# A ViT tower with experts on one Trainium2 core: where the expert weights lie, when they are loaded, and which engine splits them

## Chip, cores, metric

One core of a Trainium2 chip (trn2). The metric is device time in microseconds (us) of one execution, the median of three runs. A profiled execution with its trace stands beside them.

## The reference, cut to what matters

Sixteen images of 3x256x256 become 256 rows of 256 numbers each (grey value, Scharr edges), with a class row in front. Then one attention with 16 heads and a window of 128, one causal attention with rotary positions and 4 key heads, and a mixture of 8 experts, of which each row takes two:

```python
edge = sqrt(square(conv(gray(x), scharr))).sum(1) / 2
h = concat([cls_tok, edge]);  h = h + attn(layernorm(h), W_qkv, W_out)
h = h + ffn(layernorm(h), ...)
# in ffn: x = x + causal attention of rmsnorm(x, ln1_w); h = rmsnorm(x, ln2_w)
topw, topi = top_k(softmax(h @ gate_w.T), 2)
for e in range(8):
    g = silu(h @ w13[e, :512].T) * (h @ w13[e, 512:].T)
    out = out + (g @ w2[e].T) * wfull[:, e:e + 1]
```

The class row is the same for all images and is computed once.

## The kernel before

The program has two halves with a bridge between them. The first half goes over the images two at a time (slots 0 and 1, eight iterations). Each image has two passes of attention (a = 0 and 1), 32 in all. A pass goes over eight pairs of heads: `s0` to `s7` compute scores for the row maxima, VectorE reduces them, `mt0` to `mt3` turn the maxima of four heads each (a quad) and ScalarE copies them to `mT` (L814), from where SP sends them as rows into the stacked queries `qst` (L583, 4 KB for each quad); `st0` to `st7` compute the turned scores (TensorE, L1106 to L1109), ScalarE takes the exponential (L832), `pv0` to `pv3` multiply with the values (L1082). Between the pairs stand the other steps of other images: `o1`/`o2` (the outputs are turned, L1094), `n1`/`n2` (divided by their sums, VectorE, L1489 to L1499), `tr_o2` (turned, L1011, copied by ScalarE, L814), `out2` (projection, L1029), `sum3` (residual and statistics, L1584 to L1592, with the root on GpSimd, L681), `xn` (L1598), `tr_x`, `lgt` (L1160), `choose` (L1605 on), `rank`, `drank`, `scatter`. In `scatter` GpSimd writes each row to its two experts' regions of `hs` in HBM by indirect DMA (L734).

The order of all of this is written out by hand: the lists FIRST, BODY (a loop) and LAST name steps, and each engine goes through the same list and does its own share of each step (`go_through`). So a step's place in the list fixes its place on every engine's queue, and on SP's, which issues the transfers. LAST ends with the last pass of image 15, `run(None, (1, 1, 1), ...)`, into which LAST_BACK mixes the steps of image 14, and then with a tail: the steps of image 15 one behind another.

The expert half needs, for each of 8 experts, `w13` scaled by `ln2_w` and split into a high and a low part: `w13h` (ScalarE, L870, the high part, 2 steps of 128x1024 for each expert) and `w13l` (VectorE, L1664, scaled weights less the high part, in place of the loaded weights). The loaded weights go to `w13l`, 1 MB for each expert (L601). In LAST_BACK's last place the step `weights` issues all eight loads, behind waits for the last scatter and the residual of slot 0. `split0` to `split5` stand in the tail between the steps of image 15; experts 6 and 7 follow on VectorE behind the zero rows' positions (L1684 to L1689). Then VectorE makes the list of tiles (L1693 to L1714), which SP reads to load the tiles of rows (L631). GpSimd writes zero rows behind three experts' regions (L752), SP behind the others (L621), and SP waits for all scatters, all zero rows and the list before the first tile.

Expert weights and attention's tiles share the same memory: the expert tiles (opened under `M`) lie at addresses at which attention's tiles (opened under `A`) die. So a load must wait until what lies there is no longer used. `w13l` comes before `w13h` there, behind a filler of GAP, and overlaps `xin0` to `kst0`, among them `qst0` and `kst0`, which the last pass uses.

Then 72 tiles of 128 rows: TensorE turns the tile (L1216), multiplies with `w13h`, `w13l`, `w13h` (L1226, 12 steps), turns the hidden rows (L1234) and multiplies with the down weights `w2s` (L1241). `w2s` is one load of 4 MB behind the first two tile loads (L642); TensorE waits for it ahead of the second tile. GpSimd adds the results to `acc` in HBM (L765), and nine transfers copy `acc` to the output.

Of the kernel before, what the change touches and what calls it, by code (L numbers as in the profile page):

```python
# [7 lines left out]
P = 128  # L8
# [30 lines left out]
GAP = 1488  # L39
# [58 lines left out]
def vit_tower(nc, x, cls_tok, scharr, wqkv1, wout1, ln1, ln2, wqkv2, wo2, gate, w13, w2,  # L98
# [18 lines left out]
    def sb(ctx, name, shape, dt=F32):  # L117
        return ctx.enter_context(nc.sbuf_tensor(name, shape, dt))

    with root:  # L120
# [6 lines left out]
        cls_res = sb(root, "cls_res", [P, D])  # L127

# [6 lines left out]
        shift = sb(A, "shift", [P, 3, P])  # L135
# [15 lines left out]
        vc = [sb(A, f"vc{a}", [P, NH, HD + 1]) for a in range(2)]  # L151
# [43 lines left out]
        for s in range(2):  # L195
            z = Slot()
            slots.append(z)
            z.s = s
            z.xin = sb(A, f"xin{s}", [P, NT, C3, HW])
            z.hf = sb(A, f"hf{s}", [P, NT, D])  # L200
            z.bnf = sb(A, f"bnf{s}", [P, NT, 6])
            z.stf = sb(A, f"stf{s}", [P, NT, 2])
            z.vaf = sb(A, f"vaf{s}", [P, NT])
            z.rstdf = sb(A, f"rstdf{s}", [P, NT])
            z.qhl = sb(A, f"qhl{s}", [P, 2, 2, 2 * P], F32R)
            z.khl = [sb(A, f"khl0{s}", [P, 2, 2, KC], F32R), sb(A, f"khl1{s}", [64, 2, 1, KC], F32R)]
            z.v = [sb(A, f"v1{s}", [P, NT, NH, HD + 1])]
            if s == 0:
                late(z)
            if s == 0:  # L210
                qst = [sb(A, "qst0", [P, NH, 2 * P], F32R)]
                kst = [sb(A, "kst0", [P, NH, KC], F32R)]
        qst.append(sb(A, "qst1", [P, NH, 2 * P], F32R))
        kst.append(sb(A, "kst1", [P, NKV, KC], F32R))
        gray_raw = sb(A, "gray_raw", [P, NT, HW + 2])
# [5 lines left out]
        mT = [sb(A, f"mT{n}", [8, 2 * P]) for n in range(2)]  # L221
# [3 lines left out]
        late(slots[1])  # L225
        prob = [sb(A, f"prob{n}", [P, 2, TC]) for n in range(4)]
        stage = sb(A, "stage", [P, 1024])
        band_raw = qkv_rows[:].rearrange("p t h d -> p (t h d)").rearrange("p (f x c) -> p f x c", f=2, x=3)
        edgew_raw = rot_rows[0:70, 0, 0:2 * P].rearrange("p (f c) -> p f c", f=2)
        for z in slots:  # L230
# [6 lines left out]
        lnm = sb(M, "lnm", [P, KT])  # L237
# [22 lines left out]
        sb(M, "gap", [P, GAP])  # L260
        w13l = sb(M, "w13l", [P, NE, KT, 2 * FFN], F32R)

        w13h = sb(M, "w13h", [P, NE, KT, 2 * FFN], F32R)
# [20 lines left out]
                     9: ["rank"], 10: ["drank", "scatter"], 11: ["weights"]}  # L284
# [19 lines left out]
        def run(before, now, then, others):  # L304
# [12 lines left out]
            for p in range(PAIRS):  # L317
# [4 lines left out]
                if p % 2 == 0:  # L322
# [27 lines left out]
                + run(None, (1, 1, 1), None, [(1, 0, LAST_BACK)])  # L350
                + [(1, 1, x) for x in ("pv31", "o2", "split0", "n2", "tr_o2", "split1", "out2", "split2", "sum3", "split3", "xn", "tr_x",
                                       "split4", "lgt", "split5", "choose", "rank", "drank", "scatter", "split6", "split7")])
# [132 lines left out]
        def _(sp):  # L485
# [8 lines left out]
            for dst, src in ((shift[:], c_shift),  # L494
                             (taps[:], scharr.rearrange("f o y x -> o (f y x)").partition_broadcast(P)
                              .rearrange("p o (f y x) -> p (o f) y x", f=2, y=3)),
                             (small[:], c_small), (ident[:], c_ident), (w_qkv1[:], wqkv1),
                             (Z.h0[:, 0], cls_tok[0, 0:1, :].partition_broadcast(P).rearrange("p o d -> p (o d)"))):
                sp.dma_start(dst, src).then_inc(sem("const"), 16)
# [92 lines left out]
            def weights(i, s):  # L592

                sp.wait_ge(sem("bands"), 1)
                sp.dma_start(lnm[:], ln2).then_inc(sem("lnm"), 16)
                sp.wait_ge(sem("scat0"), 64 * ITERS + 16)
                sp.wait_ge(sem("res_saved0"), 16 * ITERS + 1)
                for e in range(NE):
                    if e == NE // 2:
                        sp.wait_ge(sem("st"), 2 * B * PAIRS)  # L600
                    sp.dma_start(w13l[:, e].bitcast(F32), w13[:, :, e]).then_inc(sem(f"w13_{e}"), 16)  # L601
# [3 lines left out]
            go_through(sp, {"weights": weights, "load": load, "gray_l": halo, "xn": residual,  # L605
# [36 lines left out]
            sp.dma_start(w2s[:], w2).then_inc(sem("w2"), 16)  # L642
# [15 lines left out]
        def _(pool):  # L658
# [70 lines left out]
            def scatter(i, s):  # L729
# [7 lines left out]

            go_through(pool, {
                "sum1": lambda i, s: rsqrt(slots[s].vaf[:], slots[s].rstdf[:], (sem("va1"), i * 2 + s + 1), (sem("rstd1"), 1)),
# [37 lines left out]
        def _(act):  # L777
# [87 lines left out]
            def weights_high(e):  # L865
                act.wait_ge(sem("lnm"), 16)
                act.wait_ge(sem(f"w13_{e}"), 16)
                act.wait_ge(sem("st"), (2 * B - 1) * PAIRS)
                for k in range(KT):
                    act.activation(w13h[:, e, k], w13l[:, e, k].bitcast(F32), ACT.Copy, scale=lnm[:, k:k + 1])\  # L870
                        .then_inc(sem("w13_high"), 1)

# [58 lines left out]
        def _(pe):  # L931
# [325 lines left out]
            pe.wait_ge(sem("w2"), 16)  # L1257
# [11 lines left out]
        def _(dve):  # L1269
# [408 lines left out]
            for e in range(NE - 2):  # L1678
                share[f"split{e}"] = lambda i, s, e=e: weights_low(e)
# [10 lines left out]
            for e in (NE - 2, NE - 1):  # L1690
                weights_low(e)
# [114 lines left out]
```

## Time and profile before

| what | value |
|---|---|
| runs | 1545.49 us median (1543.42 to 1546.62) |
| profiled execution, own time | 1546.01 us |
| its span | 1544.1 us |
| granted TensorE clock, mean | 0.951 |
| busy | PE 1323.9 (86%), DVE 882.9 (57%), ACT 552.5 (36%), POOL 378.3 (24%) |
| slices 27 and 28 of 40, TensorE | busy 2 and 7 tenths, clock 6 and 7 tenths |

Times are counted from the start of the span, in us unless marked ns. PE is TensorE's multiplication, PEld its loading of weights, DVE VectorE, ACT ScalarE, POOL GpSimd, SPq the issue of transfers by SyncE. L1664 is line 1664 of the kernel before. A granted clock of 1.00 is 2.4 GHz, 0.50 is 1.2 GHz. Busy shares are means over stages with different limits; in the two slices between the halves TensorE is mostly idle.

### The profile page before, as it was taken

How to read it: one execution, taken by the hardware profiler on the slowest of the kernel's cores; microseconds unless marked ns; L12 is line 12 of the kernel's file. 1: busy time of each engine (PE TensorE's matmuls, PEld its weight loads, DVE VectorE, ACT ScalarE, POOL GpSimd, SP SyncE). 2: the span in 40 equal slices, each digit the busy share in tenths (PEclk: the TensorE clock that was granted, in tenths of full speed). 3: DMA queues.
4: the chain of work that ended last, by engine and by line, in shares of the span. 5: the costliest groups of instructions: out<-in, count | busy, mean ns of one | idle time of the engine just before them, and what ended most of it. 6: DMA issues, size and time to landing. Idle time of an engine off the chain costs nothing.

```text
span 1544.1 us, 28943 instructions
## 1 busy us (share of the span) xinstructions
PE 1323.9 (86%) x9511; PEld 1067.9 (69%) x9512; DVE 882.9 (57%) x3145; ACT 552.5 (36%) x997; POOL 378.3 (24%) x537
## 2 busy tenths in 40 slices
PE   0577799999999999999899999865279999999994
PEld 0465678777777777777777777654158888888883
DVE  4246577777777777777776776734823333333331
ACT  1133244444444444444444444323422222222221
POOL 6001012122122122123122222211213333333332
PEclk9799899999999999999999999967579999999997
DMA  3331524524524524534444433223442222322224
GB/s 124 83 98 50 145 82 117 161 66 131 159 64 128 161 71 121 158 82 120 120 120 120 117 97 104 76 53 113 180 144 48 48 48 49 52 50 48 48 48 130
DMA packets 73863, 151.92 MB, mean 98 GB/s; under 512 B 12299, under 2 KB 51900, under 8 KB 70236
## 3 DMA queue, kind: packets, MB, share of 16 engines
q1 hardware_dynamic: 60078, 131.77, 29.6%
q0 software_dynamic: 13680, 18.77, 7.1%
q8 instruction: 64, 1.05, 0.3%
q14 instruction: 41, 0.34, 0.1%
HBM read 96.99 MB, written 55.33 MB: 99 GB/s over the span
## 4 chain that ended last, share of the span: by engine, by line
PE 63%; DMA 11%; DVE 9%; SPq 5%; ACT 4%; issue 4%; POOL 2%; POOLq 0%; DVEq 0%; ACTq 0%
PE bank L1226 6%; PE unit L1226 6%; PE unit L1106 5%; DMA qst<-mT 4%; PE bank L1082 4%; PE bank L997 4%; PE bank L1029 4%; PE bank L1019 4%; PE unit L1241 3%; PE bank L1241 3%; ACT prob L832 3%; PE unit L1107 3%; DMA qd<-qhl 3%; PE bank L1119 3%; SPq L548 2%
## 5 line engine op out<-in xcount | busy, mean ns | idle before, releaser
L832 ACT ACTIVATE prob<-unit 128x768 f32<-128x768 f32 x256 | 207.8, 812 | 207.4 <-PE unit L1109 201.4
L1107 PE MATMUL unit<-qst,kst 128*128 128x256 f32 x512 | 201.8, 423 | 0.0
L1106 PE MATMUL unit<-mask_t,identb 128*128 128x384 bf16 x512 | 173.2, 338 | 28.4 <-DMA qst<-mT 24.1
L1466 DVE TENSOR_REDUCE mx<-unit 128x2 f32<-128x512 f32 (+1 forms) x256 | 175.4, 685 | 3.4 <-PE unit L1055 2.5
L1055 PE MATMUL unit<-kst,qst 128*128 128x256 f32 (+1 forms) x512 | 159.0, 369 | 0.0
L1054 PE MATMUL unit<-mask_s,identb 128*128 128x256 bf16 (+1 forms) x512 | 138.1, 289 | 4.7 <-DVE mx L1466 4.3
L1461 DVE COPY scls<-bank 128x2 f32<-128x2 f32 x256 | 39.8, 155 | 152.3 <-PE bank L1048 150.3
L443 POOL TENSOR_TENSOR idle<-small 128x1 f32<-128x1 f32 x159 | 30.2, 190 | 388.2 <-DMA acc<-yo,orow 169.6
L1082 PE MATMUL bank<-prob,v 128*17 128x256 f32 (+1 forms) x2048 | 110.6, 334 | 12.9 <-ACT prob L832 6.3
L765 POOL DMA_INDIRECT acc<-yo,orow x72 | 112.7, 1565 | 11.8 <-issue 2.5
L1109 PE MATMUL unit<-qst,kst 128*128 128x128 f32 x512 | 115.1, 225 | 0.0
L1048 PE MATMUL bank<-kst,qst 128*128 128x130 f32 x512 | 109.5, 296 | 0.0
L1107 PEld LDWEIGHTS unit<-qst,kst 128*128 128x128 f32 x512 | 102.8, 201 | 7.1 <-issue 3.4
L1462 DVE TENSOR_REDUCE mx<-bank 128x2 f32<-128x260 f32 x256 | 107.0, 418 | 0.0
L1055 PEld LDWEIGHTS unit<-kst,qst 128*128 128x128 f32 x512 | 105.4, 206 | 0.0
L1226 PE MATMUL unit<-w13h,xT 128*128 x288 | 100.6, 411 | 1.1 <-DVE xT L1718 1.1
L1226 PE MATMUL bank<-w13h,xT 128*128 x288 | 100.4, 410 | 0.2
L1109 PEld LDWEIGHTS unit<-qst,kst 128*128 128x128 f32 x512 | 99.5, 194 | 0.0
L1723 DVE TENSOR_TENSOR sg<-sg,bank 128x512 f32<-128x512 f32 x36 | 24.8, 688 | 124.6 <-ACT sg L910 124.6
L1723 DVE TENSOR_TENSOR sg<-sg,unit 128x512 f32<-128x512 f32 x36 | 24.8, 688 | 120.5 <-ACT sg L910 120.5
L814 ACT ACTIVATE mT<-bank 8x256 f32<-8x256 f32 x128 | 47.0, 367 | 123.7 <-PE bank L1065 123.7
L1082 PEld LDWEIGHTS bank<-prob,v 128*17 128x17 f32 x2048 | 47.5, 97 | 60.7 <-ACT prob L832 25.7
(269 smaller groups left out, 2972.1 us busy)
## 6 DMA issues: line engine op xcount, KB each, us to landing
qst<-qd SPq DMA_DIRECT2D x124, 256.0 KB
qd<-qhl SPq DMA_DIRECT2D x32, 512.0 KB, 2.9
kst<-kd SPq DMA_DIRECT2D x60, 258.0 KB, 5.5
xin<-in_x SPq DMA_DIRECT2D x32, 384.0 KB, 6.7
xt<-hs SPq DMA_DIRECT2D x72, 132.0 KB, 2.1
kd<-khl SPq DMA_DIRECT2D x16, 516.0 KB, 3.9
w13l<-in_w SPq DMA_DIRECT2D x8, 1024.0 KB, 12.9
kst<-kd SPq DMA_DIRECT2D x64, 64.5 KB, 3.0
```

The lines of the kernel that those rows point to most:

```text
L765: pool.indirect_dma_start(out=acc, in_=yo[n][:], in_offset=None, compute_op=ALU.add, out_offset=bass.IndirectOffsetOnAxis(ap=orow[n][:, 0: ...
L832: act.activation(prob[p % 4][:], unit[1][:, :, 0:TC], ACT.Exp).then_inc(sem("exp"), 1)
L1048: ins = pe.matmul(near[:, u * QC:(u + 1) * QC], qst[held][:, n, 0:P], kst[held][:, key_place(n, a), 0:QC], start=False, stop=(u == 1))
L1054: pe.matmul(bank[u][:, skip:KC], identb[:], mask_s[:, a, QC + skip:SC], start=True, stop=False)
L1055: ins = pe.matmul(bank[u][:, skip:KC], qst[held][:, n, P:2 * P], kst[held][:, key_place(n, a), skip:KC], start=False, stop=True)
L1082: ins = pe.matmul(bank[5][32 * j:32 * j + HD + 1, c + t * P:c + 2 * P], z.v[a][:, t, h // rep], w[:, t * 2 * P:2 * P + t * P], start=(t == ...
L1106: pe.matmul(o[:, 0:TC], identb[:], mask_t[:, a], start=True, stop=False)
L1107: pe.matmul(o[:, 0:2 * P], kst[held][:, key_place(n, a), 2:P + 2], qst[held][:, n], start=False, stop=False)
L1109: ins = pe.matmul(o[:, 2 * P:TC], kst[held][:, key_place(n, a), P + 2:KC], qst[held][:, n, P:2 * P], start=False, stop=True)
L1226: ins = pe.matmul(bank[2 + 2 * n + half][:], xT[n][:, part, k * P:(k + 1) * P], w[:, bass.ds(e, 1), k, half * FFN:(half + 1) * FFN], start ...
L1462: dve.tensor_reduce(z.mx[:, 0, heads], near, AX.X, ALU.max).then_inc(sem("max"), 1)
L1466: dve.tensor_reduce(z.mx[:, 1, heads], far[:, :, skip:KC], AX.X, ALU.max).then_inc(sem("max"), 1)
```

## The change

The weights' two parts change places: `w13h` lies first, then `w13l`, behind a larger filler. Attention's tiles are placed anew, so that what lies under `w13l` is not used in the last pass (`qst1`, `kst1`, `vc0`, the grey tiles and others). The rows of maxima `mT` move into `shift`, which gets a fourth plane. The loads become steps of their own (`load0` to `load7`) in the last pass. `split0` (ScalarE) and `rest0` (VectorE) stand in the last pass, the others in the tail in another order: `split` is now ScalarE's part and `rest` the low part. For experts 1 and 3 ScalarE also scales the loaded weights in place and GpSimd subtracts the high part, in `rest1` and `rest3`. Of the down weights the first half is loaded in the tail (`w2_first`), the second where all were before. The waits for the last scatter and residual move from the loads to ScalarE's `split6`.

```diff
-GAP = 1488
+GAP = 1920
...
+        lnm = sb(root, "lnm", [P, KT])
...
-        shift = sb(A, "shift", [P, 3, P])
+        shift = sb(A, "shift", [P, 4, P])
...
-        vc = [sb(A, f"vc{a}", [P, NH, HD + 1]) for a in range(2)]
+        vc = [None, sb(A, "vc1", [P, NH, HD + 1])]
...
-            if s == 0:
-                late(z)
             if s == 0:
                 qst = [sb(A, "qst0", [P, NH, 2 * P], F32R)]
                 kst = [sb(A, "kst0", [P, NH, KC], F32R)]
+                late(z)
         qst.append(sb(A, "qst1", [P, NH, 2 * P], F32R))
         kst.append(sb(A, "kst1", [P, NKV, KC], F32R))
+        vc[0] = sb(A, "vc0", [P, NH, HD + 1])
...
-        mT = [sb(A, f"mT{n}", [8, 2 * P]) for n in range(2)]
+        mT = [shift[0:8, 2 * n:2 * n + 2].rearrange("p a b -> p (a b)") for n in range(2)]
...
-        late(slots[1])
         prob = [sb(A, f"prob{n}", [P, 2, TC]) for n in range(4)]
         stage = sb(A, "stage", [P, 1024])
+        late(slots[1])
...
-        lnm = sb(M, "lnm", [P, KT])
+        sb(M, "maxima", [P, 4, P])
...
         sb(M, "gap", [P, GAP])
+        w13h = sb(M, "w13h", [P, NE, KT, 2 * FFN], F32R)
         w13l = sb(M, "w13l", [P, NE, KT, 2 * FFN], F32R)
-
-        w13h = sb(M, "w13h", [P, NE, KT, 2 * FFN], F32R)
         w2s = sb(M, "w2s", [P, FT, NE, D])
...
-                     9: ["rank"], 10: ["drank", "scatter"], 11: ["weights"]}
+                     9: ["rank"], 10: ["drank", "scatter"]}
+        LAST_WEIGHTS = {0: ["lnm"], 1: ["load0"], 2: ["load1"], 5: ["load2"], 6: ["load3"], 9: ["load4"], 10: ["load5"], 11: ["load6"],
+                        12: ["load7", "split0"], 14: ["rest0"]}
...
-                + run(None, (1, 1, 1), None, [(1, 0, LAST_BACK)])
-                + [(1, 1, x) for x in ("pv31", "o2", "split0", "n2", "tr_o2", "split1", "out2", "split2", "sum3", "split3", "xn", "tr_x",
-                                       "split4", "lgt", "split5", "choose", "rank", "drank", "scatter", "split6", "split7")])
+                + run(None, (1, 1, 1), None, [(1, 0, LAST_BACK), (1, 1, LAST_WEIGHTS)])
+                + [(1, 1, x) for x in ("pv31", "o2", "split1", "split2", "w2_first", "n2", "rest1", "tr_o2", "rest2", "split3", "split4",
+                                       "out2", "sum3", "rest3", "rest4", "split5", "xn", "tr_x", "rest5", "split6", "split7", "rest6",
+                                       "lgt", "choose", "rank", "drank", "scatter")])
...
-            def weights(i, s):
-
-                sp.wait_ge(sem("bands"), 1)
+            def weight_scales(i, s):
                 sp.dma_start(lnm[:], ln2).then_inc(sem("lnm"), 16)
-                sp.wait_ge(sem("scat0"), 64 * ITERS + 16)
-                sp.wait_ge(sem("res_saved0"), 16 * ITERS + 1)
-                for e in range(NE):
-                    if e == NE // 2:
-                        sp.wait_ge(sem("st"), 2 * B * PAIRS)
-                    sp.dma_start(w13l[:, e].bitcast(F32), w13[:, :, e]).then_inc(sem(f"w13_{e}"), 16)
+
+            def weights(e):
+                sp.wait_ge(sem("st"), (2 * B - 1) * PAIRS)
+                sp.dma_start(w13l[:, e].bitcast(F32), w13[:, :, e]).then_inc(sem(f"w13_{e}"), 16)
+
+            def down_weights(i, s):
+                sp.wait_ge(*written(i, s, "o2b"))
+                sp.dma_start(w2s[:, 0:FT // 2], w2[:, 0:FT // 2]).then_inc(sem("w2"), 16)
...
-            sp.dma_start(w2s[:], w2).then_inc(sem("w2"), 16)
+            sp.dma_start(w2s[:, FT // 2:], w2[:, FT // 2:]).then_inc(sem("w2"), 16)
...
+            def weights_low(e):
+                for k in range(KT):
+                    pool.wait_ge(sem("w13_scaled"), KT * (e // 2) + k + 1)
+                    pool.tensor_tensor(w13l[:, e, k], w13l[:, e, k].bitcast(F32), w13h[:, e, k].bitcast(F32), ALU.subtract)                        .then_inc(sem("w13_split"), 1)
+
             go_through(pool, {
+                "rest1": lambda i, s: weights_low(1), "rest3": lambda i, s: weights_low(3),
...
-                act.wait_ge(sem("st"), (2 * B - 1) * PAIRS)
+                act.wait_ge(sem("st"), (2 * B - (e == 0)) * PAIRS)
+                if e == NE - 2:
+                    act.wait_ge(sem("scat0"), 64 * ITERS + 16)
+                    act.wait_ge(sem("res_saved0"), 16 * ITERS + 1)
                 for k in range(KT):
                     act.activation(w13h[:, e, k], w13l[:, e, k].bitcast(F32), ACT.Copy, scale=lnm[:, k:k + 1])\
                         .then_inc(sem("w13_high"), 1)
+                    if e in (1, 3):
+                        act.activation(w13l[:, e, k].bitcast(F32), w13l[:, e, k].bitcast(F32), ACT.Copy, scale=lnm[:, k:k + 1])\
+                            .then_inc(sem("w13_scaled"), 1)
...
-            pe.wait_ge(sem("w2"), 16)
+            pe.wait_ge(sem("w2"), 32)
...
-            for e in range(NE - 2):
-                share[f"split{e}"] = lambda i, s, e=e: weights_low(e)
+            for e in (0, 2, 4, 5, 6):
+                share[f"rest{e}"] = lambda i, s, e=e: weights_low(e)
...
-            for e in (NE - 2, NE - 1):
-                weights_low(e)
+            weights_low(NE - 1)
```

## Rows read from the trace of the kernel before

**Rows 1.** Order of time, 1070 to 1124: start us, us, engine, line, operation

```profile
1070.22 1.94 PE L1094 MATMUL bank<-ident,stage 128*128 128x128 f32 x8 [0.79 <-ACT stage L836]
...
1076.64 2.48 DVE L1664 SCALAR_TENSOR_TENSOR w13l<-w13l,lnm,w13h 128x1024 fp32r<-128x1024 f32 x2 [13.87 <-ACT w13h L870]
1079.04 0.78 DVE L1489 TENSOR_TENSOR osum<-bank,osum 128x272 f32<-128x272 f32 x2
...
1082.99 3.78 PE L1029 MATMUL bank<-w_out,yT 128*128 128x256 f32 x8 [0.69 <-ACT yT L814]
...
1088.80 0.68 DVE L1584 TENSOR_TENSOR y<-y,bank 128x512 f32<-128x512 f32 x1
...
1091.03 1.10 POOL L681 TENSOR_TENSOR rr<-va,small 128x2 f32<-128x2 f32 x1 [22.93 <-DVE va L1589]
...
1093.85 0.61 DVE L1598 TENSOR_SCALAR row<-y,rr 128x256 f32<-128x256 f32 x2
...
1102.18 0.17 DVE L1605 COPY lg<-bank 128x16 f32<-128x16 f32 x1
...
1119.86 0.20 DVE L1714 CAST tile_i<-tile_l 128x72 int32<-128x72 f32 x1
...
1123.62 0.66 PE L1216 MATMUL unit<-ident,xt 128*128 128x128 f32 x2 [19.01 <-DMA xt<-hs]
```

**Rows 2.** The chain of waits, 1122 to 1135: start us, us, what

```profile
1122.91 12.30 DMA w2s<-in_w
```

**Rows 3.** Order of time, the first expert tiles

```profile
1131.06 0.69 DVE L1723 TENSOR_TENSOR sg<-sg,unit 128x512 f32<-128x512 f32 x1 [5.77 <-ACT sg L910]
...
1135.25 1.12 PE L1234 MATMUL bank<-ident,sg 128*128 128x128 f32 x4 [4.64 <-DMA w2s<-in_w]
...
1142.61 0.60 PE L1234 MATMUL bank<-ident,sg 128*128 128x128 f32 x4
...
1147.79 0.60 PE L1234 MATMUL bank<-ident,sg 128*128 128x128 f32 x4
```

**Rows 4.** Windows: stretch, us, busy per engine (PE, PEld, DVE, ACT, POOL), clock, DMA, GB/s

```profile
1073.00:1082.00 9.00, 0.78 (x4) 0.71 (x4) 4.29 (x7) 2.19 (x2) 0.00 (x0) 0.50 1.01 388
...
1136.00:1140.00 4.00, 4.00 (x12) 3.17 (x11) 0.00 (x0) 0.60 (x1) 0.00 (x0) 0.51 0.00 0
```

**Rows 5.** The eight loads of expert weights, L601

```profile
DMA to landing us min/median/max: 5.7/12.9/19.2
```

**Rows 6.** Order of time, the last pass of attention

```profile
1050.87 1.19 SPq L583 DMA_DIRECT2D qst<-mT  x2
...
1052.83 0.36 SPq L589 DMA_DIRECT2D acc<-res  x1
...
1060.19 1.19 SPq L583 DMA_DIRECT2D qst<-mT  x2
...
1065.41 0.81 ACT L832 ACTIVATE prob<-unit 128x768 f32<-128x768 f32 x1 [1.74 <-PE unit L1109]
```

**Rows 7.** By tile, w13h: count, ns min/median/max, first and last start

```profile
L870 ACT ACTIVATE w13h<-w13l,lnm x16: 1132/1136/1147, 1075.5 to 1106.1; 128x1024 fp32r<-128x1024 f32 x16
L1664 DVE SCALAR_TENSOR_TENSOR w13l<-w13l,lnm,w13h x16: 1271/1280/1286, 1076.6 to 1110.7; 128x1024 fp32r<-128x1024 f32 x16
```

**Rows 8.** GpSimd's operation on 128x320, L711: ns min/median/max

```profile
L711 POOL TENSOR_TENSOR ra<-qkv,rope x16: 854/864/868, 147.0 to 1016.4; 128x320 f32<-128x320 f32 x16
```

**Rows 9.** Order of time, GpSimd's indirect transfers in the bridge

```profile
1106.33 1.04 POOL L734 DMA_INDIRECT hs<-row,pos  x1 [0.16 <-issue]
...
1110.82 2.02 POOL L734 DMA_INDIRECT hs<-row,pos  x1 [0.31 <-issue]
...
1116.24 0.96 POOL L752 DMA_INDIRECT hs<-zrow,zpos  x1 [0.30 <-issue]
```

**Rows 10.** GpSimd's zero rows, L752: from issue to landing

```profile
DMA to landing us min/median/max: 2.4/2.4/3.0
```

**Rows 11.** The page's costliest groups, one: busy us, mean ns, idle before

```profile
L1106 PE MATMUL unit<-mask_t,identb 128*128 128x384 bf16 x512 | 173.2, 338 | 28.4 <-DMA qst<-mT 24.1
```

More of the change, by code:

```diff
@@ L492, in load @@
                     sp.dma_start(z.xin[:, t], src).then_inc(sem(f"xin{s}"), 16)
-            for dst, src in ((shift[:], c_shift),
+            for dst, src in ((shift[:, 0:3], c_shift),
                              (taps[:], scharr.rearrange("f o y x -> o (f y x)").partition_broadcast(P)
@@ L590, in residual @@
                     .then_inc(sem(f"res_saved{s}"), 16)
-            def weights(i, s):
-                sp.wait_ge(sem("bands"), 1)
+            def weight_scales(i, s):
                 sp.dma_start(lnm[:], ln2).then_inc(sem("lnm"), 16)
-                sp.wait_ge(sem("scat0"), 64 * ITERS + 16)
-                sp.wait_ge(sem("res_saved0"), 16 * ITERS + 1)
-                for e in range(NE):
-                    if e == NE // 2:
-                        sp.wait_ge(sem("st"), 2 * B * PAIRS)
-                    sp.dma_start(w13l[:, e].bitcast(F32), w13[:, :, e]).then_inc(sem(f"w13_{e}"), 16)
+            def weights(e):
[4 more added lines that the diff above has]
+                sp.dma_start(w2s[:, 0:FT // 2], w2[:, 0:FT // 2]).then_inc(sem("w2"), 16)
             turned_maxima = {f"mt{n}{a}": lambda i, s, a=a, n=n: maxrows(i, s, a, n)
                              for a in range(2) for n in range(QUADS)}
-            go_through(sp, {"weights": weights, "load": load, "gray_l": halo, "xn": residual,
+            go_through(sp, {"lnm": weight_scales, "w2_first": down_weights, "load": load,
+                            **{f"load{e}": lambda i, s, e=e: weights(e) for e in range(NE)},
+                             "gray_l": halo, "xn": residual,
                             "lk1": lambda i, s: store(i, s, 0), "low2": lambda i, s: store(i, s, 1),
```

## The prediction

> **What bounds the kernel now.** I read the stretch between the two halves of the kernel in order of time, then the chain of waits, then the windows with the granted clock. The eight iterations of attention and the loop over 72 expert tiles keep their instructions, so each half is moved as a whole by what happens between them. That bridge is what counts [rows 1]: attention's last transposes on TensorE end at 1072.16 (1070.22 + 1.94), the experts' first one starts at 1123.62. In these 51.5 us VectorE carries the end: outputs, residual, routing, list of tiles. The low parts of the expert weights (L1664) sit between those steps. The first pair runs from 1076.64, although the sums were ready at 1072.16, because it stands ahead of L1489 in VectorE's order and its weights are loaded only behind the scatters; so L1489 starts 6.9 us late. Four more stand ahead of L1584 (its input was ready at 1082.99 + 3.78 = 1086.77, it starts at 1088.80), and the last four ahead of the list.
> A second wait follows. The down weights are one load of 4 MB, issued at 1122.91 and 12.30 us in flight [rows 2]. The first tile's hidden rows are ready at 1131.75 (1131.06 + 0.69), TensorE goes on at 1135.25: 3.5 us. The step that follows takes 7.36 us (to 1142.61), the next one 5.18 (to 1147.79): 2.2 us more [rows 3], with a granted clock of 0.51 in 1136 to 1140 [rows 4], the lower level of 1.2 GHz, behind an idle time of 4.64 us.
>
> **The change, part by part.**
> Loads. They move from behind the last scatter into the last turn of attention. Weights of 1 MB at 388 GB/s [rows 4] take 2.7 us each; the first of the eight lands after 5.7 us [rows 5]. Two are issued behind the row transfers of the second quad, two behind the residual (1052.83 + 0.36), the last four behind the row transfers of the fourth quad, from 1061.4 (1060.19 + 1.19) [rows 6]. Those four are in by about 1075 (1061.4 + 5.7 + 3 x 2.7), half of the down weights, issued at 1072.7, by some 1081. No split waits for them. What they may delay is the row transfers, priced below.
> Split of expert 0. Its two ScalarE steps (1.14 us each, [rows 7]) come ahead of the seventh exponential, which today starts at 1065.41 after 1.74 us of idle time [rows 6]. 2.3 us in a gap of 1.74: attention ends **0.5 us later**. Its VectorE part (2 x 1.28) runs while VectorE has nothing else.
> ScalarE behind it. From 1070.7 it does expert 1 (four steps now, since it scales the low part too) and expert 2: six at 1.14, to 1077.5. The copy of the turned outputs is queued behind them. VectorE and TensorE would be ready for it sooner: from L1489 to L1029 are 3.95 us [rows 1], of which some 0.4 can now run ahead, so out2 could start at 1072.7 + 3.6 = 1076.3. With the copy (0.7, TensorE's wait for it at L1029) behind the queue it starts at 1078.2 and ends, after 3.78, at 1082.0. That is the new wait: 2 us behind ScalarE in place of 6.9 behind VectorE. TensorE, too, waits there, with nothing else to do.
> VectorE. The residual's steps start at 1082.0. Today the root follows at +2.23 and takes 1.10, so it is there at 1085.3; VectorE is through at about 1084.7 and does expert 4's low parts (2.56) to 1087.3, so xn waits 2.0. It takes 0.61: 1087.9. Expert 5 to 1090.5. ScalarE makes the next copy by 1089.8, then experts 6 and 7 until 1094.4 (the exponential of the choice is queued behind them, and is wanted 1.9 us after the choice begins: hidden). Expert 6's low parts follow its second high part (1092.1) and end at 1093.4. From the choice to the end of the list are 17.9 us today (1102.18 to 1120.06, [rows 1]) with two experts' low parts in them; with one it is 15.3, to 1108.7: **11.3 us sooner**.
> GpSimd. No row shows its subtraction of 128x1024. From below, VectorE's time for the same tile, 1.28 [rows 7]; from above, in proportion from its own operation on 128x320, 0.86 x 3.2 = 2.8 [rows 8]. I take 2.8, by the engine's own row. Expert 1's two run from 1073 to 1080, ahead of the root at 1084.2; expert 3's two behind the root, 1085.3 to 1091. The time until the scatters covers them. If that cover were gone, the scatters would be later one for one.
> GpSimd's scatters start 4.15 behind the choice (1106.33 against 1102.18): 1097.6. Seven indirect issues end 10.87 later today, at 1117.20 [rows 9], and the last lands after 2.4 [rows 10], at 1119.6, just ahead of the list. Moved as a whole: 1110.8. One issue of 2.02 us stands among others of 0.96 and 1.04; it lies beside VectorE's low parts, of which one expert's are left there. Without it: 1109.8. All seven at 0.96 with gaps of 0.30, as the shortest: 1108.5. So **the last row to land, not the list, probably releases the first tile**, at 1109.8, **10.3 us sooner**. Bounds 9.3 and 11.3.
> Down weights. Half is in beforehand. The second half, 2 MB behind two tile loads, needs a fixed part, for which I take the zero rows' 2.4, and half of the other 9.9: 7.35 us from its issue, 1130.3 on today's scale, before 1131.75. The **3.5 and 2.2 us go**; if it is late, up to both stay.
> New addresses: the rows of maxima move into the tile of the shift matrices, other tiles change places. No instruction is added in a turn, so I cost it at nothing; rival E prices it.
> **Sum:** -10.3 - 3.5 - 2.2 = -16.0 (the first 0.5 is inside the -10.3). Against the profiled execution, span 1544.1 and time 1546.0, that is 1528.1 and 1530.0. The median shown, 1545.49, is 0.5 below that execution: 1529.5.
>
> **Rivals.**
> A. Row transfers starve. The fourth quad's 4 KB rows are issued at 1060.19 and wanted about 1 us ahead of the exponential at 1065.41, behind two loads on SP's own queue that end near 1061.5; the third quad's, at 1050.87, lie behind two loads as well [rows 6]. For: with eight loads in flight the median landing is 12.9 us [rows 5]. Against: here only two are, for 2.7 each. Price up to 3 us for either quad, 6 in all: 1535.5. Chance 0.09.
> B. The down weights still come last, because their second half shares the engines with other rows. The 5.7 us stay: 1535.2. Chance 0.08.
> C. Two engines at one memory. GpSimd's four subtractions run beside VectorE's low parts. For: the indirect issue of 2.02 us beside them [rows 9]. Against: all 16 low parts took 1.271 to 1.286 us, those beside the indirect issues too [rows 7]. If the four that coincide became as long as GpSimd's, 4 x (2.8 - 1.3) = 6 us: 1535.5. Chance 0.08. The Trainium skill (GPSIMD Engine Reference, Key points) has GpSimd share its interfaces to SBUF with VectorE and contend with VectorE instructions that read two inputs there, as L1664 does; by that rule rival C would be the likeliest case and the sum 1535.5. The trace bears out GpSimd's side of it and not VectorE's.
> D. The change does less than it says: something else holds the outputs' steps and only the wait for the down weights goes: 1545.5 - 5.7 = 1539.8. Against: VectorE's order shows the 6.9 us. Chance 0.03.
> E. Slower. The new home of the maxima's rows costs in each of the 32 passes. A pass sends four quads of rows, 128 in all, and TensorE already waits for them, 24.1 us ahead of L1106 [rows 11]. At 0.125 us for each quad, all on the path, the gain of 16.0 is gone, at 0.15 the kernel is slower by 0.2%, at 0.2 it takes 1545.5 - 16.0 + 25.6 = 1555.1. Against: same partitions, bytes and number of transfers. Chance 0.03.
> The forecast has 0.69.
>
> **How the numbers follow.** 1529.5 is the likeliest case. The better bounds (-11.3 in place of -10.3, and up to 2 us where ScalarE's queue is shorter than I reckon) give 1526.5; the worse (1 us in the indirect issues, 1.5 in ScalarE's queue) 1532. A, B and C end near 1535.4, and the spread of the runs is 1.5 either way: 1526.0 to 1536.5. D, E, two rivals together and a little of the forecast stay outside. A measurement of this kernel tells about 0.2%, 3.1 us, from no change. All cases but E lie beyond that on the fast side: faster 0.95, same 0.02 (E at half its price), slower 0.03.
>
> **What would show it.** In the changed profile: eight loads issued before 1065; ScalarE's first w13h step between the sixth and the seventh exponential; L1489 within 1 us of the last transposes; a wait of some 2 us for the outputs' copy behind ScalarE's splits; the first expert transpose near 1113.3; no wait for w2s and a second step of about 5.2 us; GpSimd's subtractions at about 2.8. Wrong would be: waits for qst<-mT in the last turn (A), a wait for w2s (B), low parts on VectorE above 1.4 us (C), attention's passes longer from the first on (E), or a bridge above 43 us, against 40.6 forecast (1072.7 to 1113.3).

## The result, and the profile after

| what | before | changed |
|---|---|---|
| median beside each other, one chip | 1545.38 us | 1535.24 us |
| lowest to highest of 10 runs each | 1542.26 to 1549.89 | 1530.15 to 1541.46 |
| profiled execution, its span | 1544.1 us | 1528.2 us |
| bridge: end of attention's last transposes to the experts' first | 1072.16 to 1123.62, 51.5 | 1068.33 to 1113.97, 45.6 |
| from there to the end of the span | 420.5 | 414.2 |

The ratio is 0.9931 [0.9911, 0.9951]: 10.7 us faster. The forecast was 16.0, and 1529.5 for the median; the 1535.24 measured lies in its range of 1526.0 to 1536.5, at the place where its rivals A, B and C stand. A second measurement of the same kernel, on another chip, gave 1539.89 against 1548.33, 0.9938 [0.9917, 0.9959]; one of its 12 executions (1552.30) was in a slower state and is left out of the ratio.

The profiled execution happens to be the fastest of the ten, and its span of 1528.2 us, though it equals the forecast's 1528.1, speaks for nothing: 4.2 us of it were gone before the last pass of attention began (first exponential at 1039.90, in the kernel before at 1044.11). In the second profile of the same program, with the same addresses, it began at 1046.93, and the bridge was again 45.5. So here executions are compared by stretches: **bridge 51.5 to 45.6**, where 40.6 was forecast, and **what lies behind it 420.5 to 414.2** (415.8 in the second profile), where 5.7 less was forecast. 5.9 and 4.7 to 6.3 make 10.6 to 12.2, less 0.4 in the last pass: 10.2 to 11.8, where the ratio says 10.7.

The last pass, in order of time (start, us, engine, line, operation, and in brackets the idle time ahead of it and what ended it):

```profile
1056.01 1.30 SPq L586 DMA_DIRECT2D qst<-shift  x2
1057.36 2.75 SPq L600 DMA_DIRECT2D w13l<-in_w  x4
1058.69 0.81 ACT L843 ACTIVATE prob<-unit 128x768 f32<-128x768 f32 x1 [0.96 <-PE unit L1126]
1059.40 2.18 ACT L884 ACTIVATE w13h<-w13l,lnm 128x1024 fp32r<-128x1024 f32 x2
1061.48 0.80 ACT L843 ACTIVATE prob<-unit 128x768 f32<-128x768 f32 x1
```

This answers to [rows 6]: the row transfers go out, four loads behind them, and expert 0's two high parts stand between the sixth and the seventh exponential, as forecast. Nothing waits for the rows here. The pass is 28.0 us long, from its first exponential to the start of the very last of its transposes (1067.9), 27.6 before.

The bridge, the same view, VectorE and GpSimd above all:

```profile
1066.39 1.94 PE L1111 MATMUL bank<-ident,stage 128*128 128x128 f32 x8 [0.81 <-ACT stage L847]
1067.58 0.44 DVE L1506 TENSOR_TENSOR osum<-bank,osum 128x272 f32<-128x272 f32 x1 [4.53 <-PE bank L1111]
1068.40 2.35 POOL L746 TENSOR_TENSOR w13l<-w13l,w13h 128x1024 fp32r<-128x1024 f32 x1 [4.45 <-ACT w13l L887]
1069.30 1.73 DVE L1516 TENSOR_TENSOR tmp<-osum,rden 128x256 f32<-128x256 f32 x1
1070.71 2.53 POOL L746 TENSOR_TENSOR w13l<-w13l,w13h 128x1024 fp32r<-128x1024 f32 x1
1070.95 2.56 DVE L1516 TENSOR_TENSOR tmp<-osum,rden 128x256 f32<-128x256 f32 x1
1073.66 1.08 PE L1028 MATMUL bank<-ident,tmp 128*128 128x128 f32 x4 [5.33 <-DVE tmp L1516]
1074.78 0.60 ACT L825 ACTIVATE yT<-bank 128x512 f32<-128x512 f32 x1 [2.31 <-PE bank L1028]
...
1082.57 2.83 POOL L746 TENSOR_TENSOR w13l<-w13l,w13h 128x1024 fp32r<-128x1024 f32 x1
1083.12 3.37 DVE L1681 SCALAR_TENSOR_TENSOR w13l<-w13l,lnm,w13h 128x1024 fp32r<-128x1024 f32 x1
1085.37 3.32 POOL L746 TENSOR_TENSOR w13l<-w13l,w13h 128x1024 fp32r<-128x1024 f32 x1
1086.41 2.42 DVE L1615 TENSOR_SCALAR row<-y,rr 128x256 f32<-128x256 f32 x1
...
1094.43 0.17 DVE L1622 COPY lg<-bank 128x16 f32<-128x16 f32 x1
...
1110.14 0.20 DVE L1730 CAST tile_i<-tile_l 128x72 int32<-128x72 f32 x1
...
1111.65 1.50 SPq L636 DMA_DIRECT2D xt<-hs  x2
1113.19 0.43 SPq L647 DMA_DIRECT2D w2s<-in_w  x1
1113.97 0.66 PE L1233 MATMUL unit<-ident,xt 128*128 128x128 f32 x2 [17.12 <-DMA xt<-hs]
```

VectorE takes up the outputs (L1506) even before the last transposes end: the 6.9 us in front of L1489 [rows 1] are gone. But look at the ends. The first `tmp` ends at 1071.03, just behind GpSimd's first subtraction (1070.75), the second at 1073.51, just behind GpSimd's second (1073.24); half of `row` ends at 1088.83, behind GpSimd's fourth (1088.69). Each time VectorE's instruction started within GpSimd's and came to its end only after it. The same lines over the whole execution (count, ns min/median/max):

```profile
L746 POOL TENSOR_TENSOR w13l<-w13l,w13h x4: 2347/2680/3317, 1068.4 to 1085.4; 128x1024 fp32r<-128x1024 f32 x4
L1516 DVE TENSOR_TENSOR tmp<-osum,rden x64: 416/424/2561, 126.9 to 1071.0; 128x256 f32<-128x256 f32 x64
L1615 DVE TENSOR_SCALAR row<-y,rr x32: 341/347/2424, 219.5 to 1088.8; 128x256 f32<-128x256 f32 x32
L1681 DVE SCALAR_TENSOR_TENSOR w13l<-w13l,lnm,w13h x12: 1272/1278/3365, 1060.6 to 1101.0; 128x1024 fp32r<-128x1024 f32 x12
```

The maxima are all from the moments of GpSimd's subtraction: 1.73 + 2.56 in place of 2 x 0.42, 3.37 in place of 1.28, 2.42 in place of 0.35, together 7.6 us of VectorE's time too much. Not every instruction is held: the reciprocal of 128x32 (1068.91 to 1069.26) lies wholly within GpSimd's first subtraction and stays at 0.35. `osum`, with one input from PSUM, stays at 0.44 beside it too, but it began 0.03 us before GpSimd did.

The down weights, TensorE's turns of the hidden rows in the first tiles, answer to [rows 3]:

```profile
1121.51 0.63 PE L1251 MATMUL bank<-ident,sg 128*128 128x128 f32 x4 [1.28 <-DVE sg L1739]
1127.13 0.60 PE L1251 MATMUL bank<-ident,sg 128*128 128x128 f32 x4
1132.33 0.60 PE L1251 MATMUL bank<-ident,sg 128*128 128x128 f32 x4
```

No wait for `w2s`; 5.62 us to the next, then 5.20, where before they were 7.36 and 5.18.

### The profile page after: what moved, and what is told of

Same layout as the page of the kernel before. It is cut to its first block, busy times and chain, and to the rows that moved or that the text cites. A ratio compares the mean times of both kernels' runs of the same rounds, so it can differ in the third digit from the quotient of the medians.

```text
span 1528.2 us, 28948 instructions
## 1 busy us (share of the span) xinstructions
PE 1319.9 (86%) x9511; PEld 1064.5 (70%) x9512; DVE 887.1 (58%) x3141; ACT 556.5 (36%) x1001; POOL 388.2 (25%) x541
## 4 chain that ended last, share of the span: by engine, by line
PE 65%; DVE 9%; DMA 9%; SPq 5%; ACT 5%; issue 4%; POOL 2%; POOLq 0%; DVEq 0%; ACTq 0%
PE unit L1243 6%; PE bank L1243 6%; PE unit L1123 5%; DMA qst<-shift 4%; PE bank L1099 4%; PE bank L1046 4%; PE bank L1014 4%; PE bank L1036 4%; ACT prob L843 4%; PE unit L1258 4%; PE bank L1258 3%; PE unit L1124 3%; PE bank L1136 3%; DMA qd<-qhl 3%; SPq L551 3%
## 5 line engine op out<-in xcount | busy, mean ns | idle before, releaser
L1123 PE MATMUL unit<-mask_t,identb 128*128 128x384 bf16 x512 | 172.9, 338 | 26.4 <-DMA qst<-shift 21.8
L825 ACT ACTIVATE shift<-bank 8x256 f32<-8x256 f32 x128 | 47.0, 367 | 124.6 <-PE bank L1082 124.6
```

The lines of the kernel that those rows point to most:

```text
L1123: pe.matmul(o[:, 0:TC], identb[:], mask_t[:, a], start=True, stop=False)
```

## The experiments

Three chips ran them: the changed kernel again, e1, e3 and e4 on one, e5, e6, e9 and e10 on a second, e2 and e11 on a third, each beside the kernel before. The table has all of them; the bridge comes from each one's trace, as above. e1, e2 and e10 leave a part of the computation out or do another in its place, and their output is wrong.

| kernel | us | ratio to before | bridge | rest |
|---|---|---|---|---|
| changed, again | 1539.89 | 0.9938 [0.9917, 0.9959] | 45.5 | 415.8 |
| e1 no subtraction | 1535.47 | 0.9922 [0.9898, 0.9946] | 39.7 | 415.7 |
| e2 no scaling either | 1532.27 | 0.9907 [0.9882, 0.9932] | 38.0 | 416.0 |
| e3 all on VectorE | 1534.28 | 0.9923 [0.9898, 0.9949] | 39.8 | 415.5 |
| e4 down weights whole | 1543.38 | 0.9972 [0.9953, 0.9990] | 45.5 | 420.0 |
| e5 late loads | 1544.18 | 0.9957 [0.9930, 0.9984] | 47.8 | 414.8 |
| e6 expert 0 split in the tail | 1543.69 | 0.9950 [0.9925, 0.9975] | 47.7 | 415.9 |
| e9 reordered | 1530.71 | 0.9868 [0.9833, 0.9902] | 36.9 | 416.1 |
| e10 GpSimd copies | 1534.60 | 0.9896 [0.9863, 0.9929] | 41.2 | 414.6 |
| e11 loads behind the scatters | 1542.26 | 0.9976 [0.9956, 0.9995] | 48.7 | 415.9 |

Medians of single kernels scatter by several us (their intervals say so); the bridges of the changed kernel's two profiles differ by 0.1. Differences of two or three us are therefore read from the bridge. One thing in it is chance: in e1 and e10 the last transposes ran at the higher clock and took 1.06 us, in all other traces 1.94, so that the count of those two starts 0.9 us sooner. Where this matters, the text counts from ScalarE's copy just ahead of the transposes to the experts' first one: 48.2 in the changed kernel's second profile, 41.5 in e1, 40.7 in e2, 42.5 in e3, 43.0 in e10.

**The changed kernel again.** No edit.

> The changed kernel once more, as the yardstick of this chip, and a second profile of it. Theory T (GpSimd's subtractions hold up VectorE): the bridge from the last transposes to the first expert transpose is 45 to 46 us again, tmp (L1516) and the residual's scaling (L1615) again have an instruction of over 2.4 us each. Theory S (that was chance of one execution): these are short here and the bridge is about 38 to 40. The start of the last pass tells whether attention's half was faster by its own (it began 4.2 us earlier in the first profile): if the new addresses make it faster, it is again about 1040; if it is chance, it lies anywhere within some 5 us. Time about 0.993 of before.

The bridge repeats within 0.1 us and the rest within 1.6; the moment at which the last pass begins does not (1039.90 and 1046.93).

**e1, GpSimd's subtractions left out.**

```diff
-                "rest1": lambda i, s: weights_low(1), "rest3": lambda i, s: weights_low(3),
...
-            pe.wait_ge(sem("w13_split"), KT * NE)
+            pe.wait_ge(sem("w13_split"), KT * (NE - 2))
+            pe.wait_ge(sem("w13_scaled"), 4)
```

> GpSimd's four subtractions are left out (experts 1 and 3 then multiply with scaled weights where the low part belongs), ScalarE's extra scaling stays. Theory T: 7.6 us go from the path (3.5 at tmp, 2.1 at expert 4's low parts, 2.1 at xn), so about 1527.5 for 1535.2; tmp takes 0.43 for each half, no L1681 above 1.3. Of the first 3.5 some come back as a wait for the copy behind ScalarE's splits: VectorE and TensorE are ready at some 71.3 and ScalarE at 72.5 in the first profile's last digits, so 5.5 to 7.6 in all. Rival R (ScalarE's longer queue is what cost the bridge): below 2 us go.

The bridge falls by 5.8 to 39.7, and every maximum of VectorE's lines with it:

```profile
L1516 DVE TENSOR_TENSOR tmp<-osum,rden x64: 417/422/428, 127.0 to 1073.3; 128x256 f32<-128x256 f32 x64
L1615 DVE TENSOR_SCALAR row<-y,rr x32: 345/347/353, 219.5 to 1086.6; 128x256 f32<-128x256 f32 x32
L1681 DVE SCALAR_TENSOR_TENSOR w13l<-w13l,lnm,w13h x12: 1276/1281/1335, 1065.7 to 1098.8; 128x1024 fp32r<-128x1024 f32 x12
```

That is the cause of the missing 5 us. Of VectorE's 7.6 us too much, 5.8 were on the path by the bridge, and 6.6 by the count from ScalarE's copy (1070.18 here, 1074.65 in the changed kernel), which leaves out that these transposes took 1.06. The rest shows here: with VectorE on time, ScalarE's queue is the next wait, as the forecast had it.

```profile
1070.18 0.60 ACT L846 ACTIVATE stage<-bank 128x512 f32<-128x512 f32 x1 [0.96 <-PE bank L1098]
1070.92 1.06 PE L1110 MATMUL bank<-ident,stage 128*128 128x128 f32 x8 [0.81 <-ACT stage L846]
...
1076.91 0.57 ACT L824 ACTIVATE yT<-bank 128x512 f32<-128x512 f32 x1
1077.54 0.80 PE L1045 MATMUL bank<-w_out,yT 128*128 128x256 f32 x1 [2.78 <-ACT yT L824]
```

The copy follows ScalarE's splits without a pause and TensorE waits 2.78 us for it; in the changed kernel ScalarE had stood idle for 2.31 us ahead of the same copy (1074.78).

**e2, ScalarE's scaling left out as well.**

```diff
-                    if e in (1, 3):
-                        act.activation(w13l[:, e, k].bitcast(F32), w13l[:, e, k].bitcast(F32), ACT.Copy, scale=lnm[:, k:k + 1])\
-                            .then_inc(sem("w13_scaled"), 1)
```

> GpSimd's subtractions and ScalarE's four extra steps are left out (experts 1 and 3 multiply with their unscaled weights where the low part belongs). Against the run without the subtractions alone (bridge 40.0) this takes the two extra steps of 1.04 us out of ScalarE's queue ahead of the outputs' copy. If the forecast's wait behind ScalarE's splits is real, the copy starts 1.3 to 2.1 us sooner behind the last transposes and the bridge is 38 to 39; if it was hidden, it stays at 40.

38.0, 1.7 less than e1. But 0.9 of the 1.7 is the clock of e1's last transposes: counted from ScalarE's copy, e2 is 0.8 shorter (40.7 for 41.5). So the two of the four ScalarE steps that stand ahead of the outputs' copy, 2.3 us of work, were worth 0.8; ScalarE now stands idle for 0.94 us ahead of that copy.

**e3, all low parts on VectorE**, GpSimd's part and ScalarE's scaling gone, nothing left out of the computation.

```diff
-            for e in (0, 2, 4, 5, 6):
+            for e in range(NE - 1):
                 share[f"rest{e}"] = lambda i, s, e=e: weights_low(e)
```

> The low parts of experts 1 and 3 go to VectorE too, in their places in the list, ScalarE's extra scaling goes. Theory T: VectorE has four instructions of 1.28 more (5.1 us), of which those of expert 1 fit into its wait for out2 (3.3 us idle there), those of expert 3 delay xn, and GpSimd holds nothing up: 4 to 6 us faster than the changed kernel, about 1530. Rival R': what was split off to GpSimd was worth its 5.1 us on VectorE: slower than the changed kernel or the same.

39.8, as short as with the subtractions left out, though VectorE does four more of 1.28 us. Handing two experts to GpSimd was meant to spare VectorE 5.1 us and made the bridge 5.7 longer. By the ratios (0.9923 and 0.9938, intervals overlapping) the difference is not established; by the bridge it is, and in both traces the last transposes took 1.94. The kernel still computes the whole result, so this is the plainest evidence of what GpSimd's part cost.

**e10, GpSimd copies in place of subtracting**: the low parts of experts 1 and 3 are wrong by their high parts.

```diff
-                    pool.tensor_tensor(w13l[:, e, k], w13l[:, e, k].bitcast(F32), w13h[:, e, k].bitcast(F32), ALU.subtract)
+                    pool.tensor_copy(w13l[:, e, k], w13l[:, e, k].bitcast(F32))
```

> GpSimd's four subtractions become copies in place of the same tile, one input instead of two (experts 1 and 3 then multiply with scaled weights where the low part belongs). Theory U (any GpSimd pass over such a tile keeps VectorE's instructions with two inputs in SBUF waiting until it ends): tmp, L1681 and the scaling of xn still have instructions that end with GpSimd's, and the bridge shrinks only as the copies are shorter. Theory V (only GpSimd's two-input operations hold the interface): no VectorE instruction is longer than without GpSimd, bridge 40 as where the subtractions are left out.

```profile
1076.88 1.04 POOL L746 CAST w13l<-w13l 128x1024 fp32r<-128x1024 f32 x1 [2.93 <-ACT w13l L887]
1076.92 1.27 DVE L1516 TENSOR_TENSOR tmp<-osum,rden 128x256 f32<-128x256 f32 x1
```

A copy with a single input holds VectorE too, for as long as it runs: `tmp` takes 1.27 in place of 0.42 and ends (1078.19) behind the copy (1077.92). The longest low part was 2.06, the longest `row` 1.12. The bridge is 41.2, 1.5 above e1's, at the same clock of the last transposes.

**e4, the down weights as one load again.**

```diff
-"split2", "w2_first", "n2"
+"split2", "n2"
...
-            sp.dma_start(w2s[:, FT // 2:], w2[:, FT // 2:]).then_inc(sem("w2"), 16)
+            sp.dma_start(w2s[:], w2).then_inc(sem("w2"), 16)
```

> The down weights in one load of 4 MB behind the first tiles, as before; all else as changed. The forecast's term: 3.5 us of wait and 2.2 of the lower clock come back, 5.7 in all, about 1541. Rival: in the changed kernel the second step took 5.6 and TensorE still idled 1.3 there, so a smaller part of it was won, 3.5 or less.

```profile
1129.43 1.12 PE L1251 MATMUL bank<-ident,sg 128*128 128x128 f32 x4 [3.98 <-DMA w2s<-in_w]
1136.11 0.60 PE L1251 MATMUL bank<-ident,sg 128*128 128x128 f32 x4
1141.28 0.60 PE L1251 MATMUL bank<-ident,sg 128*128 128x128 f32 x4
```

The wait of 3.98 us and the long step (6.68, then 5.17) are back, bridge unchanged, rest 420.0, 4.2 more than in the changed kernel's profile on the same chip. By the ratios it is 5.3 us (0.9972 - 0.9938 = 0.0034), with intervals that just overlap. That half of the change stands by itself.

**e5 and e11, the loads late again.** In e5 all eight loads come behind the last pass's products, and expert 0 is split in the tail; e11 has the wait for the last scatter ahead of them as well.

```diff
-                        12: ["load7", "split0"], 14: ["rest0"]}
+        LAST_WEIGHTS = {0: ["lnm"]}
...
-"pv31", "o2", "split1"
+"pv31", "load0", "load1", "load2", "load3", "load4", "load5", "load6", "load7", "o2", "split0", "rest0", "split1"
...
+                sp.wait_ge(sem("scat0"), 64 * ITERS + 16)
```

(The last line is e11's alone.)

> The eight loads go back to the tail (behind the last pass's pv31), with them expert 0's split and low part; waits, addresses and the rest as changed. Theory L (the early loads are what lets the outputs' steps start at once): the first weights land 5.7 us after the issue, each further 2.7 us, and the low part of expert 0 stands before n2 again, so n2 starts some 9 us after the last transposes in place of 0 and tr_o2's copy waits for the third load: the bridge grows from 45.9 by 6 to 10, ratio about 0.998 to 1.000. Rival (ScalarE and VectorE are so full in the tail that the loads hide behind them): 0 to 2 us.

> As the run with late loads, but each load also waits for image 14's scatter, as before the change; in the run without that wait SP's queue ran ahead and issued the loads some 13 us before the last transposes ended, so that they were hardly late. Theory L (early loads are what lets the outputs' steps start at once): the first load is issued about 1 us before the last transposes, as before; n2 starts some 7 us behind them, ScalarE's third expert has to wait for its load (5.7 + 2 x 2.7 = 11 us after the first issue), tr_o2's copy with it; bridge 53 to 57. Rival (the order of the splits alone made the gain): bridge at most 50.

```profile
1069.96 10.18 SPq L599 DMA_DIRECT2D w13l<-in_w  x8
```

In e5 this did not do what it was to do: SP goes through its list well ahead of the engines, and the loads went out 13 us before the last transposes ended (1083.29). Its forecast of 6 to 10 us more in the bridge missed (2.3), and the bridge of 47.8 measures little but expert 0's split in the tail (e6 has 47.7). In e11:

```profile
1071.16 7.84 SPq L600 DMA_DIRECT2D w13l<-in_w  x8
1077.03 2.19 ACT L884 ACTIVATE w13h<-w13l,lnm 128x1024 fp32r<-128x1024 f32 x2 [2.75 <-DMA w13l<-in_w]
...
1080.61 0.78 DVE L1506 TENSOR_TENSOR osum<-bank,osum 128x272 f32<-128x272 f32 x2
...
1081.88 0.76 DVE L1516 TENSOR_TENSOR tmp<-osum,rden 128x256 f32<-128x256 f32 x2
...
1085.38 4.07 DVE L1681 SCALAR_TENSOR_TENSOR w13l<-w13l,lnm,w13h 128x1024 fp32r<-128x1024 f32 x2 [2.74 <-ACT w13h L884]
```

Now ScalarE waits for the first load and VectorE comes to the outputs at 1080.61, 4.25 us behind the last transposes (1076.36). The bridge is 48.7, 3.2 above the changed kernel's. The forecast of 53 to 57 missed, and its rival of at most 50, the order of the splits, came in.

Two things keep e11 short of the state before. Both `tmp` began ahead of GpSimd's subtraction and were not held (0.76 for the two); two low parts were (4.07 in place of 2.47), so that VectorE lost 5.8 us to GpSimd and not 7.6. And the loads went out 5.2 us ahead of the end of the last transposes, where it was 2.5 in the kernel before (1069.66 to 1072.16). Of the 3.2 us, 2.2 come already from expert 0's split in the tail, which e6 has alone with the loads early (next); the lateness of the loads adds 1.0. With the loads as late as before it could be up to 2.7 more, an estimate from these times, since ScalarE waits for the first of them. What the loads are worth without GpSimd was not tried either.

**e6, expert 0's split in the tail, loads early.**

```diff
-                        12: ["load7", "split0"], 14: ["rest0"]}
+                        12: ["load7"]}
...
-"pv31", "o2", "split1"
+"pv31", "o2", "split0", "rest0", "split1"
```

> Only expert 0's split and low part go from the last pass to the tail, ahead of n2; the loads stay early. By the forecast's sums: 0.5 us less in the last pass, in the bridge 2 x 1.04 more in ScalarE's queue and VectorE's n2 about 3 us later: bridge 48 to 50. Rival: GpSimd's subtractions start 2.1 us later too and then hit other VectorE instructions, so the bridge may change by less than 2 us either way.

47.7: 2.2 us more in the bridge, for a split worth 0.4 in the pass. By the ratio it is not faster than the changed kernel.

**e9, a better order**: e3, with fewer low parts ahead of the steps that others wait for, expert 5's between the positions and the list, those of 6 and 7 behind the list.

```diff
-"out2", "sum3", "rest3", "rest4", "split5", "xn", "tr_x", "rest5", "split6", "split7", "rest6",
-"lgt", "choose", "rank", "drank", "scatter"
+"out2", "sum3", "split5", "xn", "tr_x", "rest3", "rest4", "split6",
+"lgt", "choose", "split7", "rank", "drank", "scatter"
...
             dve.tensor_copy(tile_i[:, 1], tile_l[:]).then_inc(sem("tile_i"), 1)
+            for e in (NE - 2, NE - 1):
+                weights_low(e)
```

> All low parts on VectorE, none between sum3 and xn; expert 3's and 4's behind tr_x, expert 5's ahead of the list of tiles, experts 6's and 7's behind the list, ScalarE's expert 7 behind the choice. Against the version with all low parts on VectorE in the old places (bridge 40.2): xn 3.7 us sooner, choice again 0.5 sooner; behind that the list needs 12.2 us and GpSimd's scatters and zero rows 13.3 with their landing, about as there. Bridge 36, ratio about 0.989. Rival: the low parts behind the list (5.0 us) are late for TensorE, which waits for all sixteen before its first product: then the bridge is 36 but the time from there to the end grows by up to 2 us.

```profile
1086.09 0.62 DVE L1611 TENSOR_SCALAR row<-y,rr 128x256 f32<-128x256 f32 x2 [0.62 <-POOL rr L686]
...
1107.12 0.20 DVE L1726 CAST tile_i<-tile_l 128x72 int32<-128x72 f32 x1
...
1107.23 4.87 DVE L1677 SCALAR_TENSOR_TENSOR w13l<-w13l,lnm,w13h 128x1024 fp32r<-128x1024 f32 x4
...
1112.15 0.69 PE L1229 MATMUL unit<-ident,xt 128*128 128x128 f32 x2 [18.32 <-DVE w13l L1677]
```

Bridge 36.9 and 0.9868 [0.9833, 0.9902], 19.7 us under the kernel before by the medians: faster than the kernel before and than the changed one, whose interval ends above e9's. The list now ends 32.1 us behind the last transposes (1075.26 to 1107.32; in the changed kernel 42.0, 1068.33 to 1110.34), but TensorE waits at its first transpose for the last low part, which ends at 1112.10. Its wait stands ahead of the transposes, which don't need it; the tile was issued at 1108.62 and in the changed kernel the transpose followed 2.3 behind that issue. So some 1.2 us more lie there; that was not tried.

## Why the prediction was wrong by 5 us

The forecast at its likeliest, 1529.5, missed by 5.7 us. That 1535.24 lies in the range is owed to the rivals priced near 1535.4, and the number alone could not say which of the three it was; the trace does. Two of the prediction's own signs of being wrong appeared: a bridge above 43 us (45.6), and a low part above 1.4 us (3.37), the sign of rival C.

**GpSimd's subtraction: the step that failed.** The forecast took 2.8 us for each, "ahead of the root" and "behind the root", with the time until the scatters as their cover. The size is right (2.35 to 3.32), and GpSimd's own queue is indeed not waited for. What was wrong is that this cover is for GpSimd's queue alone: each subtraction stops VectorE, which is on the path at just that time. The forecast put this at nothing. Rival C had the place and gave 6 us; e1 shows 5.8 (6.6 from ScalarE's copy) and e3 5.7. That its price fits so well is in part luck. Its mechanism was drawn too weakly: it reckoned with low parts as long as GpSimd's own, and the runs show a whole instruction's wait, which catches small ones most (0.42 to 2.56). The Trainium skill (GPSIMD Engine Reference, Key points) says that GpSimd shares its interfaces to SBUF with VectorE and contends with VectorE instructions that have two inputs there or run in a mode that uses two ports. The traces agree for `tmp` and the low parts, which have two inputs; `row`, with one tensor input in SBUF, was held as well (2.42 in place of 0.35), and whether it ran in such a mode no trace shows. I put 0.08 on that case, against the rule, because 16 low parts beside GpSimd's issues of indirect transfers were not slower [rows 7]. Those rows held no arithmetic of GpSimd on large tiles, and so could not speak against it. The 2.02 us issue, taken as a sign of contention, was a poor one too. In the kernel before there are issues of 1.57 (1107.68) and 1.52 (1114.41) too, which the forecast did not count; the second of these lies beside no low part, and one of 0.96 (1109.55) lies beside some; in e1 two issues lie beside low parts (1097.63 and 1098.89, low parts from 1097.60 to 1100.15) and take 0.96 each. What stretches an issue stays open.

**VectorE's chain.** Its start was right: L1506 at 1067.58, ahead of the transposes' end. With the subtractions out the bridge is 39.7 against 40.6 forecast, so the other terms of the bridge hold within 1 us together; with the last transposes at 1.94, as forecast, it would be about 38.8 (an estimate, 39.7 less the 0.9 by which they were shorter), which is within 2. How much of the gain is due to the early loads is less sure than the forecast's 6.9 us suggest: with late loads and expert 0's split in the tail, e11 gives back 3.2 us, and what the new order of the splits did was not tried by itself.

**The wait of 2 us for the copy behind ScalarE.** Not there in the changed kernel, since VectorE was later; there in e1 (TensorE waits 2.78, of which 0.69 would be the copy itself). Taking two of ScalarE's steps away in e2 gives 0.8 us. The step was sound in kind, on the condition that VectorE is not held; 2 us were too much.

**What releases the first tile.** The forecast said that it is the last zero row and not the list. Wrong: the tile's issue follows the list's end by 1.31 us before (1120.06 to 1121.37), by 1.31 in the changed kernel (1110.34 to 1111.65), by 1.31 in e1 (1108.20 to 1109.51) and by 1.30 in e9. The zero rows' landing of 2.4 was added to the end of the issue; counted from its start (1107.78) it comes at 1110.18, just under the list. This cost the forecast 1 us of gain, and e1's bridge is indeed shorter than the forecast one.

**Down weights.** 3.5 + 2.2 forecast. The wait went whole, the second step fell by 1.74 (7.36 to 5.62), and the stretch behind the bridge by 4.7 to 6.3; e4 puts it at 4.2 by the trace and 5.3 by the ratios. Right in kind; e4's figures lie 0.4 to 1.5 us below the 5.7.

**Attention.** The split's 0.5 us against 0.4 measured (27.6 to 28.0). No wait for rows in the last turn (rival A is out), idle time for them 21.8 us over all passes against 24.1 [rows 11], so the new home of the maxima costs nothing that the profile shows (rival E, a slower kernel, is out). Rivals B and D are out by the rows above. That the time before the last pass differs by up to 13 us between profiled executions (1039.90 in the changed kernel's first, 1053.12 in e5's) was no part of the forecast, and its cause stays open. A slip in the chances: same and slower have 0.02 and 0.03, more together than the 0.03 of rival E, which alone leads there.

## What to carry over

An engine's free time is only half of what a moved step needs: ask also which of the other engines' instructions reach the same memory at that moment, and whether one of them is on the path. Work given to GpSimd in a stretch that VectorE bounds should be counted at up to GpSimd's duration on VectorE, unless a row with arithmetic of like size on both shows otherwise (here the four subtractions took 11.0 us, VectorE lost 7.6 and the bridge 5.8). Here it was cheaper to leave the work to VectorE (e3), and to put it behind the steps that others wait for (e9). A row can speak against a rule only where it shows that rule's own case.

## What the runs showed of the hardware

In these traces `tmp`, the low parts and `row` on VectorE, begun within GpSimd's subtraction of 128x1024, each ended only behind it; a reciprocal of 128x32 did not wait. GpSimd's own instruction is stretched too, from 2.35 us with only a reciprocal and a held `tmp` beside it to 3.32 between a low part and a `row`. A GpSimd copy of the same tile holds VectorE as well, and takes 1.04 to 2.03.

The last pass of attention, on nearly the same work each time, took 23.9 to 30.0 us, by the level at which the clock happened to stand in its middle. Windows of 4 us over it (stretch, us, busy of PE, PEld, DVE, ACT, POOL, granted clock, DMA, GB/s), first the changed kernel, then e1:

```profile
1047.90:1051.90 4.00, 1.95 (x11) 1.92 (x11) 2.75 (x11) 0.60 (x1) 1.08 (x1) 0.80 0.57 156
1051.90:1055.90 4.00, 4.00 (x30) 2.91 (x29) 1.83 (x15) 1.59 (x4) 0.00 (x0) 0.50 0.99 367
```

```profile
1055.85:1059.85 4.00, 1.95 (x16) 1.85 (x16) 2.75 (x11) 1.17 (x2) 1.09 (x1) 1.00 0.57 160
1059.85:1063.85 4.00, 3.34 (x39) 2.53 (x38) 3.26 (x22) 2.03 (x6) 1.28 (x2) 1.00 0.98 369
```

In both, TensorE is busy for 1.95 of the first 4 us; then one is at a clock of 0.50 (1.2 GHz) and does 30 multiplications in 4.00 us, the other stays at 1.00 (2.4 GHz) and does 39 in 3.34. Why only one of them fell is not shown. The changed kernel's second profile stayed at 0.50 to the end of the pass and took 30.0. e6, e10 and e1 (26.0, 24.3, 23.9) had luck here and the other profiles (27.6 to 30.0) less; a difference of a few us in a single execution of this kernel says nothing about an edit.
